# Attention scores and maxima as four column groups of 32, TensorE's heads without a loop

## The diff under test

The maximum product, the score product and the two band products of the causal attentions, one instruction of 128 stationary columns each before, are now four instructions of 32 stationary columns with `tile_position=(0, j)`; the moving operand of each is the whole one as before. The two transposes and the products of the general mask stay. TensorE's program of the heads is written out in Python, 16 times, where no general mask is applied.

```diff
                     for n, i in enumerate([at] if kind == "keys" else at):
-                        last = pe.matmul(bank[:, n * w:(n + 1) * w], q_max[b][0:rows_m, i * P:(i + 1) * P],
-                                         k_max[b][0:rows_m, lo:hi], start=True, stop=True, skip_group_check=True)
+                        for j in range(0, P, 32):
+                            last = pe.matmul(bank[j:j + 32, n * w:(n + 1) * w],
+                                             q_max[b][0:rows_m, i * P + j:i * P + j + 32], k_max[b][0:rows_m, lo:hi],
+                                             start=True, stop=True, skip_group_check=True, tile_position=(0, j))
...
-                    last = pe.matmul(bank[0:rows, lo - base:hi - base], k_exp[b][0:rows_e, kt * P:kt * P + rows],
-                                     q_exp[b][0:rows_e, lo:hi], start=True, stop=True)
+                    for j in range(0, rows, 32):
+                        to = min(j + 32, rows)
+                        last = pe.matmul(bank[j:to, lo - base:hi - base], k_exp[b][0:rows_e, kt * P + j:kt * P + to],
+                                         q_exp[b][0:rows_e, lo:hi], start=True, stop=True, tile_position=(0, j))
                     if mode == "rel":
...
                             for t in range(PARTS):
-                                last = pe.matmul(bank[0:rows, x0 - base:x1 - base], flip[:, :],
-                                                 band_e[b][:, t, x0 - kt * P:x1 - kt * P], start=False,
-                                                 stop=True, skip_group_check=True)
+                                for j in range(0, rows, 32):
+                                    last = pe.matmul(bank[j:j + 32, x0 - base:x1 - base], flip[:, j:j + 32],
+                                                     band_e[b][:, t, x0 - kt * P:x1 - kt * P], start=False,
+                                                     stop=True, skip_group_check=True, tile_position=(0, j))
                     if mode == "tri" and lo == kt * P:
-                        last = pe.matmul(bank[0:rows, lo - base:lo - base + P], flip[:, :], bands[:, 0, :],
-                                         start=False, stop=True, skip_group_check=True)
+                        for j in range(0, rows, 32):
+                            last = pe.matmul(bank[j:j + 32, lo - base:lo - base + P], flip[:, j:j + 32], bands[:, 0, :],
+                                             start=False, stop=True, skip_group_check=True, tile_position=(0, j))
...
-                    per_head(steps)(pe)
+                    if general:
+                        per_head(steps)(pe)
+                    else:
+                        for h in range(H):
+                            steps(pe, h, h // 2, h % 2)
```

## The program it belongs to

```python
# layer 0 and 1, self attention (T = 2048), causal
scores = jnp.einsum('bhid,bhjd->bhij', q, k)
scores = scores + bias[None]            # layer 0 only: bias by clipped distance, 0..128
scores = jnp.where(causal[None, None], scores, -jnp.inf)
attn = jax.nn.softmax(scores, axis=-1)
y = jnp.einsum('bhij,bhjd->bhid', attn, v)
...
# layer 0 and 1, cross attention (2048 queries, 1601 keys)
attn = jax.nn.softmax(logits + mask, axis=-1)
out = jnp.einsum('bhqk,bhkd->bhqd', attn, v)
```

## The kernel as it stood

| | |
|---|---|
| median of 3 runs | 3450.7 us |
| the profiled execution | 3441.19 us, span 3439.0 us |
| TensorE busy | 2884.3 us (84%), 16958 products, granted clock 0.903 |
| weight loads busy | 1230.9 us (36%), 16958 |
| VectorE busy | 2254.1 us (66%) |
| ScalarE busy | 1889.7 us (55%) |
| L851, x0a and x1a | 1024 each, 323.0 and 322.4 us |
| L864, x0a and x1a | 832 each, 310.3 and 312.9 us |
| L900, x0a and x1a | 1664 records each, 221.9 and 201.7 us |

### Profiler output for the unedited kernel

How to read it: one execution, slowest core, us unless ns; L and a number is a source line. 1 busy time by engine, 2 the same in 40 slices (tenths; PEclk the granted TensorE clock), 3 DMA queues, 4 the chain that set the end, 5 groups by cost and what they waited for, 6 DMA issues and landing times. The chain is left out here.

```text
span 3439.0 us, 57592 instructions
## 1 busy us (share of the span) xinstructions
PE 2884.3 (84%) x16958; PEld 1230.9 (36%) x16958; DVE 2254.1 (66%) x4445; ACT 1889.7 (55%) x3628; POOL 286.6 (8%) x520
## 2 busy tenths in 40 slices
PE   6899999969999999573479999986399999997581
PEld 3244444422333332331343444443123333333471
DVE  3777777558888885337648777726688888871112
ACT  5366666535777777346335666653437777775110
POOL 2000000011000000003111000000210000000103
PEclk9799999978999999786788999998669999999695
DMA  3352222121111110100033212100221111100341
GB/s 115 93 167 60 55 56 56 72 76 34 34 49 33 33 48 10 42 0 0 10 92 91 56 51 51 46 10 0 70 66 51 33 33 49 33 25 1 110 156 52
DMA packets 120193, 182.48 MB, mean 53 GB/s; under 512 B 32341, under 2 KB 89590, under 8 KB 120074
## 3 DMA queue, kind: packets, MB, share of 16 engines
q1 hardware_dynamic: 114250, 161.57, 16.6%
q10 hardware_dynamic: 4288, 15.21, 1.3%
q0 software_dynamic: 1536, 4.20, 0.4%
HBM read 147.83 MB, written 32.24 MB: 52 GB/s over the span
## 5 line engine op out<-in xcount | busy, mean ns | idle before, releaser
L979 ACT ACTIVATE x1a_probs<-x1a_scores 128x512 f32<-128x512 f32 (+1 forms) x832 | 424.4, 617 | 225.9 <-PE x1a_scores L864 225.9
L979 ACT ACTIVATE x0a_probs<-x0a_scores 128x512 f32<-128x512 f32 (+1 forms) x832 | 438.7, 599 | 197.1 <-PE x0a_scores L864 196.5
L1033 DVE TENSOR_REDUCE x1a_max_part<-x1a_ring 128x1 f32<-128x512 f32 x768 | 476.7, 683 | 86.3 <-PE x1a_ring L851 81.7
L1033 DVE TENSOR_REDUCE x0a_max_part<-x0a_ring 128x1 f32<-128x512 f32 x768 | 483.0, 684 | 73.9 <-PE x0a_ring L851 71.2
L979 ACT ACTIVATE c_mask<-a0a_scores 128x512 f32<-128x512 f32 (+3 forms) x640 | 321.2, 535 | 236.3 <-PE a0a_scores L871 147.7
L979 ACT ACTIVATE a1a_probs<-a1a_scores 128x512 f32<-128x512 f32 (+3 forms) x640 | 298.2, 542 | 199.3 <-PE a1a_scores L864 112.5
L851 PE MATMUL x1a_ring<-x1a_k_max,x1a_q_max 97*128 97x512 bf16 (+1 forms) x1024 | 322.4, 350 | 33.8 <-DMA x1a_k_max<-kx_parts 33.2
L851 PE MATMUL x0a_ring<-x0a_k_max,x0a_q_max 96*128 96x512 bf16 (+1 forms) x1024 | 323.0, 351 | 18.5 <-DMA x0a_k_max<-kx_parts 17.9
L864 PE MATMUL x1a_scores<-x1a_q_exp,x1a_k_exp 100*128 100x512 bf16 (+1 forms) x832 | 312.9, 384 | 19.0 <-ACT x1a_probs L979 9.2
L864 PE MATMUL x0a_scores<-x0a_q_exp,x0a_k_exp 99*128 99x512 bf16 (+1 forms) x832 | 310.3, 384 | 9.0 <-DMA x0a_q_exp<-x0a_max_row 4.5
L1033 DVE TENSOR_REDUCE a0a_max_part<-a0a_ring 128x1 f32<-128x512 f32 (+3 forms) x384 | 216.7, 587 | 72.5 <-PE a0a_ring L851 70.8
(11 more groups left out here) (354 smaller groups left out, 3702.4 us busy)
## 6 DMA issues: line engine op xcount, KB each, us to landing
e1x_w<-in_L_ffn_W_dram SPq DMA_DIRECT2D x16, 1024.0 KB, 8.2
c_mask<-in_mask_1x1xSxS_ff_dram ACTq DMA_DIRECT2D x4, 3202.0 KB, 20.5
q_parts<-a_parts SPq DMA_DIRECT2D x48, 128.0 KB, 1.8
k_parts<-a_parts SPq DMA_DIRECT2D x48, 128.0 KB, 1.8
a0a_q_max<-q_parts SPq DMA_DIRECT2D x16, 192.0 KB, 2.9
a0a_q_max<-q_parts SPq DMA_DIRECT2D x48, 64.0 KB, 2.7
a0a_k_max<-k_parts SPq DMA_DIRECT2D x16, 192.0 KB, 3.1
a0a_k_max<-k_parts SPq DMA_DIRECT2D x48, 64.0 KB, 2.8
```

The lines of the kernel that those rows point to most:

```text
L979: act.activation(probs[(b * NG + g) % 2][kt - kts[0]][0:rows, lo:hi], scores[score_bank(n, b)][0:rows, lo - base:hi - base], ACT.Exp).then ...
L1033: dve.tensor_reduce(max_part[:, at, c:c + 1], bank[:, 0:w], op=ALU.max, axis=AX.X).then_inc(emptied, 1)
```

## A guess before measuring

TensorE was taken to bound the attention stages. 161 us saved at borders, less 31 us for full-array turnings and 85 us for narrow products, left 45 us net: 3405 us forecast, range 3340 to 3490.

## Measured

New time over old: 0.9618, so faster.

The changed kernel takes 3318.19 us (median of 4 runs, 3315.61 to 3319.02) against 3449.45 us: ratio 0.9618, 95% interval 0.9601 to 0.9635, 131 us faster. The profiled execution took 3319.02 us, its span is 3316.9 us.

What follows compares the result with a forecast made beforehand.

Steps and rivals of the forecast that it cites:

- The size of the border: Borders around each product with v: 0.24 us lost per turn, 672 turns, 161 us saved by one common grouping.
- 31 us back at the full-array turnings: Two full-array turnings per head get such borders instead: 128 x 0.24 = 31 us lost again.
- The counts: Turns in the attentions: 13 x 16 in each cross attention, 8 x 16 in each causal one, 672 in all.
- term for narrow products: Products of 65 and 128 columns as quads, 108 ns per quad: 40 plus 45 us more, 85 together.
- the quads of 512 columns: Score and maximum products: four column groups of 512 columns should stream in the same 0.21 us as one whole product.
- VectorE keep a little of the gain: In the attentions VectorE, then over 90% busy, may keep a little of the 45 us net gain.
- Writing the loop out brings nothing: TensorE's head loop showed no large gaps, so writing it out gains nothing; four times the instructions must be fetched.
- The way to slower that was named: bf16 quads at 0.24 us, by unhidden weight loads or instruction fetch, narrow ones alike: about 3600 us; slower overall 0.28.

## Afterwards

### Why the direction was right and the time outside the range

The forecast was 3405 us, with a range of 3340 to 3490; measured were 3318.19 us against 3449.45.

**What made the kernel faster.** The main cause is that TensorE no longer changes between full-array products and products in column groups around every product with v. Such a pair of changes costs about 0.2 us: in the first cross attention, before, the product with v started 0.31 us after the maximum product ahead of it, and the next score product 1.00 us after it; after, 0.22 and 0.86 us. With 702 pairs before and 126 after, 576 went; the gain of 131 us is 0.23 us for each. With the score, band and v products in column groups and the maxima whole, the 1754 additional pairs made the kernel 335 us slower, 0.19 us each. Two other readings fall: writing the loop out alone changes nothing (3444.05 against 3445.59 us), and cutting the whole products into more and finer ones, written out, makes the kernel 26 us slower. The Trainium skill, TensorEngine Tiling (Array Packing), Key Properties, says that changing the tiling mode drains TensorE, and changing the tile alone does not. The traces agree: a quad (the four products of 32 stationary columns that replace a whole one) starts 0.86 us after the product with v, whose columns alone take 0.85 us, and the full-array turning of the output still starts 0.34 us after the quad ahead of it, where a quad starts after 0.22.

**The size of the border was right, its fit to 3 us in part luck.** The prediction took 0.24 us per turn (one product with v between full-array products), 161 us saved for 672 turns and 31 us back at the full-array turnings. The counts were a little off: each cross attention was given 13 turns a head and each causal one 8, while they have 16, 13, 8 and 7 in order of time, 704 in all. Without its term for narrow products the sum gives 3450.7 - 161 + 31 = 3321 us, 3 us from the measured time. But 576 pairs at 0.24 us make 138 us where the attentions gained 130, and single attentions miss on both sides (the first causal attention, a0a, 11 us short, the second, a1a, 5 over).

**The step that failed: the price of narrow products.** The prediction charged 85 us because a quad of narrow products (65 or 128 moving columns) was to take 108 ns, four times about 27 ns, an estimate for one pair of weight load and product. But those 27 ns are the time in which 65 columns stream through a whole array, and four groups stream side by side; the prediction granted that to the quads of 512 columns and not to the narrow ones. Measured, 28 products of 65 columns in four groups take 0.22 us, 8 ns each, where seven whole ones took 0.21; and four of 128 columns take 0.06 us, what one whole product took. So the term of 85 us comes to about nothing, and that is why 3318 us lies below the range from 3340. The same page of the Trainium skill, TensorEngine Tiling (Array Packing), Instruction Overhead, gives about 60 cycles for each matmul. Taken as a price of each product in turn, that is 25 ns at 2.4 GHz (an estimate from the page); the measured 8 ns per product contradict this, and fit it only if the four groups bear it side by side. The measurement decides.

**VectorE kept nothing in the first cross attention.** The prediction let VectorE keep a little of the gain. It went to 93% there (attention x0a), and x0a still gained 42.7 us, where its 176.5 pairs at 0.24 us make 42.4.

**"Writing the loop out brings nothing" was half wrong.** This step did not move the forecast, since the changed kernel is written out. Writing out alone gives 3444.05 against 3445.59 us, a ratio of 0.9995 (0.9986 to 1.0005). But with column groups and the loop kept the kernel takes 3456.76 us, a ratio of 1.0033 (1.0020 to 1.0046) to the kernel before and some 139 us more than without the loop. At the twenty jumps back TensorE stood still for 3.2 us on average with nothing recorded that held it, and behind the one followed in the trace it then worked almost 10 us at half clock (0.50 and 0.55 in windows of 5 us, 1.00 ahead of the pause). The cause is the length of the loop body, and column groups aren't needed for it: full-array products cut into pieces of 128 moving columns, with 32702 products where there were 16958 and no column groups but those of the product with v, take 3644.02 us with the loop and 3471.59 without. That the body is fetched again in each round is the reading that the bytes support (0.95 MB of instructions in 400 us with the long body, 0.08 MB with the short one, which has no pause). The amount alone is not the cause, since the written-out kernel moves 0.84 MB in such a stretch without a pause; that TensorE waits for the fetch at the jump is argued, for the fetch itself shows in no wait. The prediction read that the short loop showed no gaps, and so took the written-out form to be worth nothing also for a body two and a half times as long (9104 products in x0a where there were 3600).

**The way to slower that was named** was a quad of 0.24 us, by loads that do not hide or by instruction fetch. The quads kept 0.22 us. Instruction fetch may have cost something once: in a0a TensorE paused for 3.4 us with nothing to wait for, behind a stretch in which the DMA engines were 93% busy (301 GB/s). That the transfers held up the instructions was not tested.

**Still open:** why a1a gained 27.8 us, where 95.5 pairs at 0.24 us make 23; why a0a gained only 42.5, where 223.5 pairs make 54 (4.0 us of pauses with nothing to wait for, among them the one of 3.4 us, are part of it). The column groups that run apart in the causal attentions, told of at the end, may have to do with both; that was not tested.

### What to carry to other kernels

Where one product runs in column groups between full-array ones, put its neighbours into the same grouping if their order can't be changed: read the price from starts on both sides of the border, count the borders, and price four products that run side by side as one, not as four in turn. Alternating the two forms was the worst of all here (335 us slower). If a change multiplies the instructions in a loop body, look at the jump back; writing the loop out can be worth nothing alone and everything together with the change.

### What the hardware showed that was not expected

- Four products of 32 stationary columns cost TensorE no more than one of 128, down to 65 moving columns: 28 in 0.22 us.
- In the causal attentions the four column groups run apart from one another: the records of one quad start at different times, and two of the next four score products start at the same time as later parts of the product with v, which stands ahead of them in the program. TensorE's timeline of a1a, changed kernel:

```profile
2014.72 0.39 PE L868 MATMUL a1a_scores<-a1a_q_exp,a1a_k_exp 99*32 99x512 bf16 x2
2014.72 0.60 PE L906 MATMUL a1a_o_ps<-a1a_probs,a1a_v_head 128*32 128x256 f32 x2
```

- In the loop with the long body a jump back cost about 7 us, 3.2 of them standing still; the granted clock stayed at half for almost 10 us behind the pause that was followed.
